# Order of loads and work, shared copies, and router columns merged with base columns in a decoder layer

**Profiler page.** One profiled execution on the slowest core, in us unless ns is written; L12 is line 12 of the kernel. 1 busy time (PEld: TensorE's weight loads), 2 busy tenths in 40 slices (PEclk: granted clock), 3 DMA queues, 4 the chain that ended last, 5 costly groups with the idle time before them and its releaser, 6 DMA issues.

```text
span 145.0 us, 2442 instructions; the slowest of 8 cores (143.9 to 145.0 us)
## 1 busy us (share of the span) xinstructions
PE 138.0 (95%) x846; PEld 120.2 (83%) x846; DVE 115.5 (80%) x167; ACT 99.9 (69%) x201; POOL 4.4 (3%) x14
## 2 busy tenths in 40 slices
PE   3999997999999999999999999999999999999981
PEld 3997695998888889888899898998888888788970
DVE  0072533889799999999967999999999999992882
ACT  3060120285685999999999998699999999960210
POOL 3010000400000000000000000000000000000100
PEclk9999999999999999999999999999999999999997
DMA  4899999999999999999999999999999990000002
GB/s 105 224 272 337 311 332 349 389 303 330 353 341 339 358 332 350 355 326 353 328 314 317 330 327 323 336 373 326 335 326 356 348 317 41 0 0 5 2 0 72
DMA packets 7501, 39.25 MB, mean 271 GB/s; under 512 B 961, under 2 KB 1217, under 8 KB 3394
## 3 DMA queue, kind: packets, MB, share of 16 engines
q1 hardware_dynamic: 7346, 38.97, 80.3%
q10 hardware_dynamic: 144, 0.13, 0.3%
HBM read 38.84 MB, written 0.26 MB: 270 GB/s over the span
## 4 chain that ended last, share of the span: by engine, by line
PE 77%; DMA 11%; DVE 4%; SPq 4%; issue 1%; POOL 0%; DVEq 0%; ACT 0%
PE bank L384 17%; PE bank L386 17%; PE bank L385 17%; DMA wo<-in_w_o 11%; PE bank L466 7%; PE bank L390 6%; PE bank L520 5%; PE bank L506 5%; SPq L307 1%; PE bank L448 1%; SPq L303 1%; PE bank L565 1%; SPq L321 1%; DVE acc L781 1%; DVE rows L792 1%
## 5 line engine op out<-in xcount | busy, mean ns | idle before, releaser
L809 DVE TENSOR_TENSOR w_lo<-w,w_hi 128x1024 fp32r<-128x1024 f32 x52 | 61.6, 1219 | 2.1 <-ACT w_hi L652 1.9
L652 ACT CAST w_hi<-w 128x1024 fp32r<-128x1024 f32 x52 | 52.9, 1048 | 8.2 <-DMA w<-in_weights 8.2
L466 PE MATMUL bank<-ctx,w 128*128 128x128 f32 x192 | 23.3, 275 | 0.0
L466 PEld LDWEIGHTS bank<-ctx,w 128*128 128x128 f32 x192 | 22.5, 192 | 0.6 <-issue 0.5
L384 PE MATMUL bank<-w_hi,ctx_hi 128*128 128x512 f32 x40 | 16.6, 414 | 0.0
L386 PE MATMUL bank<-w_hi,ctx_lo 128*128 128x512 f32 x40 | 15.7, 393 | 0.0
L385 PE MATMUL bank<-w_lo,ctx_hi 128*128 128x512 f32 x40 | 15.6, 390 | 0.0
L384 PE MATMUL bank<-w_hi,ot_hi 128*128 128x512 f32 (+1 forms) x36 | 14.0, 390 | 0.0
L386 PE MATMUL bank<-w_hi,ot_lo 128*128 128x512 f32 (+1 forms) x36 | 13.3, 369 | 0.0
L385 PE MATMUL bank<-w_lo,ot_hi 128*128 128x512 f32 (+1 forms) x36 | 13.3, 369 | 0.0
L384 PE MATMUL bank<-w_hi,rows_t_hi 128*128 128x512 f32 x32 | 13.3, 415 | 0.0
(11 more groups left out here) (145 smaller groups left out, 213.0 us busy)
## 6 DMA issues: line engine op xcount, KB each, us to landing
w<-in_weights SPq DMA_DIRECT2D x31, 1024.0 KB, 18.4
bias<-in_pos_bias SPq DMA_DIRECT2D x8, 256.0 KB, 18.2
w<-in_weights SPq DMA_DIRECT2D x2, 512.0 KB, 7.6
ffn<-in_w_base SPq DMA_DIRECT2D x1, 1024.0 KB, 18.0
qkv<-in_w_qkv SPq DMA_DIRECT2D x2, 384.0 KB, 7.8
ffn<-in_w_routed SPq DMA_DIRECT2D x1, 272.0 KB, 19.4
x_rows<-in_x SPq DMA_DIRECT2D x1, 256.0 KB, 5.8
ctx<-in_ctx_t SPq DMA_DIRECT2D x1, 256.0 KB, 6.5
```

Source lines behind the costliest of these rows:

```text
L466: ins = pe.matmul(to[:, cols(m)], slot_raw[s][:, at:at + P], ctx_raw[:, cols(c)], start=c == 0 and m == 0, stop=c == KC - 1, skip_group_ch ...
L652: act.copy(slot_hi[j % HI_SLOTS][:, at], slot_raw[i % SLOTS][:, at]).then_inc(hi_ready, 1)
L809: dve.tensor_tensor(slot_lo[i % SLOTS][:, at], slot_raw[i % SLOTS][:, at], slot_hi[j % HI_SLOTS][:, at].bitcast(F32), ALU.subtract).then_i ...
```

**Old kernel.**

- Time, median of 3 runs (lowest, highest): 146.68 us (146.44, 146.68)
- Profiled execution: its time, its span on the slowest core: 146.78 us, 145.0 us
- Spans of the 8 cores: 143.9 to 145.0 us
- Busy: PE, PEld, DVE, ACT, POOL: 138.0, 120.2, 115.5, 99.9, 4.4 us
- Moved by DMA, mean rate: 39.25 MB, 271 GB/s
- DMA rate from 4 to 8 us of the span: 236 GB/s
- Granted TensorE clock: full in 39 of 40 slices, 0.7 in the last

**Task.**

```python
x = x + attn(layernorm(x), Wqkv, bqkv, Wo, bo)        # x (8, 128, 512); one head of 128
h = layernorm(x)
q = rmsnorm(h, ln_weight) @ w_q.T                     # 32 heads of 128: w_q (4096, 512)
k, v = ctx @ w_k.T, ctx @ w_v.T                       # ctx (8, 128, 512)
s = where(mask, q @ k.T + position_bias, -inf)        # per head, no scale
s = where(mask, softmax(s), 0)
x = x + (h + (s @ v) @ w_out.T)                       # w_out (512, 4096)
y = layernorm(x)
gates = top2_normalised(softmax(y @ router_W.T))      # 8 experts
x = x + y @ base_W.T + 2 * sum_e gates_e * (y @ lora_A_e) @ lora_B_e    # rank 16
```

**Modification.** The output weights of the own attention are loaded first and the mask and first bias later; K0 still comes in two halves, after x and the QKV weights. V0 becomes the fourth piece, and the lists of all engines are ordered anew; the set of native pieces is K0, K1, K2, K4, K6, K7 instead of K0, K1, K2, K3, K5, K6. Copies of K and Q products are divided between ScalarE and VectorE. Warm-up matmuls read a tile of zeros that VectorE writes, instead of the identity from GpSimd. The router and adapter columns (136) are multiplied in one pass together with the first 136 base columns; the other 376 base columns form one pass. The output is stored as columns 136 to 511 and 0 to 135. The ring of attention outputs has three buffers instead of four.

```diff
-    "K0 K1 K2 K3 V0 Q0 Q1 Q2 K4 Q3 Q4 Q5 V1 V2 V3 K5 V4 Q6 O0 O1 K6 V5 K7 Q7 O2 V6 O3 O4 V7 O5 O6 O7 "
+    "K0 K1 K2 V0 Q0 Q1 Q2 V1 Q3 Q4 K3 Q5 K4 O0 V2 K5 V3 V4 K6 O1 V5 Q6 Q7 K7 V6 V7 O2 O3 O4 O5 O6 O7 "
...
-DIRECT = {("K", 0), ("K", 1), ("K", 2), ("K", 3), ("K", 5), ("K", 6)}
+DIRECT = {("K", 0), ("K", 1), ("K", 2), ("K", 4), ("K", 6), ("K", 7)}
...
-TAKEN_BY = {piece: "dve" if piece in DIRECT else "act" for piece in PRODUCTS}
+DIRECT_BY_DVE = {("K", 1), ("K", 7)}
+TAKEN_BY = {piece: "dve" if piece in DIRECT_BY_DVE else "act" for piece in PRODUCTS}
...
 TURN = {piece: t for t, piece in enumerate(TURNS)}
+KEPT_BY_ACT = {("K", 3), ("Q", 2), ("Q", 3), ("Q", 5), ("Q", 7)}
+KEPT_BY = {piece: "act" if piece in KEPT_BY_ACT else "dve" for piece in TURNS}
...
-OT_RING = 4
+OT_RING = 3
...
 ORDER = {
     "sp": [
-        "first.0 x ctx given qkv.0 qkv.1 bias.0 first.1 piece.1 mask piece.2 wo piece.3 piece.4 piece.5 piece.6",
-        "piece.7 bias.1 piece.8 piece.9 piece.10 bias.2 piece.11 piece.12 piece.13 piece.14 piece.15 piece.16",
-        "bias.3 piece.17 piece.18 ffn.0 bias.4 piece.19 ffn.1 piece.20 piece.21 bias.5 piece.22 ffn.2 piece.23",
-        "bias.6 piece.24 piece.25 piece.26 piece.27 piece.28 bias.7 piece.29 piece.30 piece.31",
+        "wo x given.0 qkv.0 mask qkv.1 first.0 ctx first.1 piece.1 piece.2 piece.3 piece.4 piece.5 piece.6 bias.0",
+        "piece.7 bias.1 piece.8 piece.9 piece.10 piece.11 piece.12 piece.13 bias.2 piece.14 bias.3 piece.15",
+        "piece.16 piece.17 piece.18 piece.19 ffn.0 bias.4 piece.20 piece.21 bias.5 piece.22 ffn.1 ffn.2 bias.6",
+        "piece.23 piece.24 piece.25 piece.26 piece.27 bias.7 piece.28 piece.29 piece.30 piece.31",
     ],
...
     "pe": [
-        "warm_up.9 warm_up.10 project.K.0.0 own_rows project.K.0.1 warm_up.5 own_qkv spread_rows own_turn_qk",
-        "project.K.0.2 own_scores project.K.0.3 project.K.1.0 own_turn project.K.1.1 own_weigh project.K.1.2",
-        "own_out project.K.1.3 project.K.2.0 project.K.2.1 project.K.2.2 project.K.2.3 cross_rows project.K.3.0",
-        "project.K.3.1 project.K.3.2 project.K.3.3 project.V.0.0 project.V.0.1 project.V.0.2 project.V.0.3",
...
+        "warm_up.9 warm_up.14 own_rows warm_up.4 own_qkv spread_rows own_turn_qk project.K.0.0 own_scores",
+        "project.K.0.1 project.K.0.2 own_turn project.K.0.3 own_weigh project.K.1.0 own_out project.K.1.1",
+        "project.K.1.2 project.K.1.3 project.K.2.0 project.K.2.1 project.K.2.2 cross_rows project.K.2.3",
+        "project.V.0.0 project.V.0.1 project.V.0.2 project.V.0.3 project.Q.0.0 project.Q.0.1 project.Q.0.2",
+        "project.Q.0.3 warm_up.2 project.Q.1.0 turn.Q.0 project.Q.1.1 project.Q.1.2 scores.0 project.Q.1.3",
...
+        "project.O.5.3 project.O.6.0 project.O.6.1 project.O.6.2 project.O.6.3 sum_columns ffn",
     ],
...
     "act": [
-        "ctx given_high own_rows own_turn_qk own_exp own_turn own_weigh high.0.0 cross_rows high.0.1 high.1.0",
-        "high.1.1 high.2.0 take.V.0 high.2.1 take.Q.0 high.3.0 high.3.1 take.Q.1 high.4.0 high.4.1 take.Q.2",
...
+        "given_high own_rows ctx own_turn_qk own_exp own_turn take.K.0 own_weigh high.0.0 high.0.1 cross_rows",
+        "take.K.2 high.1.0 high.1.1 take.V.0 high.2.0 high.2.1 take.Q.0 high.3.0 high.3.1 take.Q.1 high.4.0",
+        "high.4.1 exp.0 take.Q.2 high.5.0 high.5.1 keep.Q.2 normalise.0 high.6.0 high.6.1 take.V.1 turn_probs.0",
...
     "dve": [
-        "own_norm ctx_low given_low own_qkv bias_x mask bias_mask.0 own_top keep.K.0 own_inverse own_out keep.K.1",
-        "cross_norm keep.K.2 low.0.0 cross_low low.0.1 keep.K.3 low.1.0 low.1.1 low.2.0 low.2.1 bias_mask.1",
-        "keep.Q.0 low.3.0 low.3.1 keep.Q.1 low.4.0 low.4.1 scores.0 keep.Q.2 low.5.0 low.5.1 inverse.0",
...
+        "zeros own_norm given_low mask own_qkv bias_x ctx_low own_top own_inverse own_out keep.K.1 cross_norm",
+        "low.0.0 low.0.1 cross_low low.1.0 low.1.1 low.2.0 low.2.1 keep.Q.0 low.3.0 low.3.1 bias_mask.0 scores.0",
+        "keep.Q.1 low.4.0 low.4.1 inverse.0 bias_mask.1 low.5.0 low.5.1 scores.1 low.6.0 low.6.1 low.7.0 low.7.1",
...
-        ROUTED_BANK, FFN_BANK = PRODUCT_BANK[0], (PRODUCT_BANK[1], SCORES)
+        ROUTED_BANK, BASE_BANK = PRODUCT_BANK
+
+        OUT_PART = ((BASE_BANK, slice(0, C - ROUTED), slice(ROUTED, C)),
+                    (ROUTED_BANK, slice(ROUTED, 2 * ROUTED), slice(0, ROUTED)))
...
-            sp.dma_start(out[:, 0:C // 2], acc[:, 0:C // 2]).then_inc(out_stored[0], 16)
+            sp.dma_start(out[:, ROUTED:C], acc[:, ROUTED:C]).then_inc(out_stored[0], 16)
...
-                pe.wait_ge(ident_ready, 1)
+                pe.wait_ge(zeros_ready, 1)
                 for _ in range(n):
-                    pe.matmul(WARM[:, 0:P], ident[:, :], ident[:, :], start=True, stop=True)
+                    pe.matmul(WARM[:, 0:P], mid[:, :], mid[:, :], start=True, stop=True)
...
-                after(pe, turn_copied, t - 1)
+                if t >= 2:
+                    pe.wait_ge(turn_copied[KEPT_BY[TURNS[t - 2]]], KEPT_AS[TURNS[t - 2]])
...
+                def routed_and_base(part, c):
+
+                    first = part[:, ROUTED * c:ROUTED * (c + 1)]
+                    away = BASE_AT + C * c - ROUTED * c
+                    return bass.AP(first.tensor, first.offset, [list(first.ap)[0], [away, 2], [1, ROUTED]])
+
                 def routed_half(h):
-                    at = [slice(PIECE + ROUTED * c, PIECE + ROUTED * (c + 1)) for c in range(KC)]
-                    to = ROUTED_BANK[:, 0:ROUTED]
+                    to = ROUTED_BANK[:, 0:2 * ROUTED]
                     pe.wait_ge(rows_t_hi_ready, 2 + h)
                     for c in (2 * h, 2 * h + 1):
                         for part in ffn_s:
-                            pe.matmul(to, rows_t[0][:, cols(c)], part[:, at[c]], start=c == 0 and part is ffn_s[0],
-                                      stop=False, skip_group_check=True)
+                            pe.matmul(to, rows_t[0][:, cols(c)], routed_and_base(part, c),
+                                      start=c == 0 and part is ffn_s[0], stop=False, skip_group_check=True)
                     pe.wait_ge(rows_t_lo_ready, 2 + h)
                     for c in (2 * h, 2 * h + 1):
-                        ins = pe.matmul(to, rows_t[1][:, cols(c)], ffn_s[0][:, at[c]], start=False, stop=c == KC - 1,
-                                        skip_group_check=True)
+                        ins = pe.matmul(to, rows_t[1][:, cols(c)], routed_and_base(ffn_s[0], c), start=False,
+                                        stop=False, skip_group_check=True)
                     return ins
 
                 def base(c):
-                    for h, to in enumerate(FFN_BANK):
-                        at = slice(C * c + C // 2 * h, C * c + C // 2 * (h + 1))
-                        three_pass(to[:, 0:C // 2], [t[:, cols(c)] for t in rows_t], [t[:, at] for t in ffn_s],
-                                   c == 0, False)
+                    at = slice(BASE_AT + C * c + ROUTED, BASE_AT + C * (c + 1))
+                    three_pass(BASE_BANK[:, 0:C - ROUTED], [t[:, cols(c)] for t in rows_t], [t[:, at] for t in ffn_s],
+                               c == 0, False)
...
-                lora_b = [[part[:, FFN_AT[3] + C // 2 * h:FFN_AT[3] + C // 2 * (h + 1)] for part in ffn_s]
-                          for h in range(2)]
+                lora_b = [[part[:, LORA_B_AT + at.start:LORA_B_AT + at.stop] for part in ffn_s]
+                          for bank_, in_bank, at in OUT_PART]
...
+            def keep(kind, g):
+                act.wait_ge(turned, TURN[kind, g] + 1)
+                after(act, scores_done, g - (1 if kind == "Q" else KV_RING - 1))
+                to = qt[g % 2] if kind == "Q" else kt[g % KV_RING]
+                act.copy(to[:, :], TURN_BANK[TURN[kind, g] % 2][:, :]).then_inc(turn_copied["act"], 1)
...
-                act.dma_start(out[:, C // 2:C], acc[:, C // 2:C]).then_inc(out_stored[1], 16)
+                act.dma_start(out[:, 0:ROUTED], acc[:, 0:ROUTED]).then_inc(out_stored[1], 16)
...
-                for h in range(2):
-                    at = cols(h, C // 2)
+                for h, (of, in_bank, at) in enumerate(OUT_PART):
                     dve.wait_ge(ffn_done, h + 1)
-                    dve.scalar_tensor_tensor(out=acc[:, at], in0=FFN_BANK[h][:, 0:C // 2], scalar=rstd[:, 0:1],
+                    dve.scalar_tensor_tensor(out=acc[:, at], in0=of[:, in_bank], scalar=rstd[:, 0:1],
                                              in1=acc[:, at], op0=ALU.mult, op1=ALU.add).then_inc(result_ready, 1)
```

More of the change, by code:

```diff
@@ L48 @@
 TURN = {piece: t for t, piece in enumerate(TURNS)}
+KEPT_BY_ACT = {("K", 3), ("Q", 2), ("Q", 3), ("Q", 5), ("Q", 7)}
+KEPT_BY = {piece: "act" if piece in KEPT_BY_ACT else "dve" for piece in TURNS}
+KEPT_AS = {piece: [p for p in TURNS if KEPT_BY[p] == KEPT_BY[piece]].index(piece) + 1 for piece in TURNS}
 SLOTS = 8
@@ L52 @@
 KV_RING = 5
-OT_RING = 4
+OT_RING = 3
```

(124 more changed lines are left out.)

1 line of the change is left out of this document (removed), and 51 rows, old and new, of the table ORDER.

**Forecast.** The tensor engine was taken as the bound in the middle, from 60 to 100 us. Head 1.4 us, less 0.25 us filler, plus tail 0.4 us: about 1.6 us off 146.68, so 145.1 us, range 143.9 to 146.5.

**Effect.** Run time stayed within half a per cent, up by 0.33%.

The changed kernel takes 147.1 us (median of 11 runs, 146.71 to 147.35) against 146.44 us of the kernel before (11 runs made beside them); the ratio is 1.0033 with a 95% interval of 1.0019 to 1.0047. By the ratio it is slower by about 0.5 us where 1.6 us less were forecast. The mean span of a core agrees: 144.66 us over the changed kernel's 11 runs, 144.23 us over 32 runs of the kernel before that were made beside the first four experiments. A few runs of every set took about 163 to 166 us, with a lower granted clock on part of the chip, and ratios and mean spans leave them out.

The account below looks back on a forecast made before the run.

Parts of the forecast that it names:

- 1.15 us from the head: Head: 1.4 us sooner from earlier x and output weights, less 0.25 us for the new filler of two.
- 0.4 us from the tail: Tail: saves one chunk's 0.2 us, 0.1 us in adapter products, 0.1 us of the last sum's 0.48 us.
- The middle neither gains nor loses: Middle: tensor engine busy without a gap from 60 to 100 us, work nearly whole, so no change by itself.
- The head's 1.4 us: Head: last own product near 19.5 us instead of 22.98, 3.5 us sooner, less 2.1 us, about 1.4 us net.
- the forecast's 2.1 us: Head: at the last own product five K chunks of about 1.06 us are done instead of seven.
- the 1.1 us forecast: Head: with only 256 KB ahead of x instead of 512 KB, x lands about 1.1 us sooner.
- The filler: Head sum: the new filler of two takes 0.25 us back.
- The tail's sign: Tail: about 0.4 us saved, the router's four passes taking no more than 0.42 us with 272 columns instead of 136.
- 0.5 us as forecast: Tail: three base matmuls of 376 columns take 0.5 us a chunk, against six of 256 columns at 0.12 us each.
- The rival: V0 fourth: split pieces wanted 4 us earlier during VectorE's own-attention norm; two or three 1 us waits, 147.3 us; slower: 0.10.

Follow-up runs that it names:

- the first four experiments: Changed kernel with ten warm-ups for 14 (1.0013); no filler, Q0 before K2's copy (1.0024); old tail (1.0012); these three together (0.9962); ratios to kernel before.

**Why the forecast of 1.6 us less was wrong.**

**The main cause.** The forecast had 1.15 us from the head (1.4 us less 0.25 us for the filler) and 0.4 us from the tail. Neither came. The new head (own attention's output weights and x loaded first, 23 warm-ups ahead of the own rows, K0 later) did gain TensorE time, 0.89 us at the start of V0, the first split piece, on the median core; but of this 0.05 us was left at the column sums, the products with ones that open the tail. The tail, with the router's columns merged with base columns, costs 0.3 to 0.4 us: from the column sums to the end it takes 13.98 to 14.08 us in four traces with the merged columns, and 13.63 to 13.71 us in six of seven with the old tail. Putting the old tail back took the ratio from 1.0033 to 1.0012. So the tail is most of the 0.5 us lost against the kernel before. Head and tail together are 1.9 us of the 2.1 us between forecast and result; the rest is not located.

**"The middle neither gains nor loses" failed.** Its evidence was TensorE busy without a gap from 60 to 100 us. That is true after the change too, and does not show that time saved ahead of it arrives. In the changed kernel 0.84 us went between V0 and the column sums. Q0 began with a wait of about 0.35 us, because ScalarE now copies K2's product before it rounds Q0's first half; with the order of these two exchanged V0 to Q0 took 2.87 us instead of 3.22 us. From Q0 on 0.45 us more went: 0.36 us is the filler and 0.09 us the rest. None of it shows as a wait for a load there: although the DMA share is 0.99 or 1.00 from 8 to 100 us, before and after, at about 334 GB/s, ScalarE waited for weights on none of the eight cores between V0 and the column sums, and TensorE's only wait was the one at Q0 (waits over 0.15 us). The Trainium skill, page "HBM Reference", section "Specifications (TRN2)", gives about 358 GB/s for a core when both cores of a pair stream. The trace stays below it, 334 GB/s at a full share, so the measured rate decides. And the gain can arrive: with four warm-ups fewer, no filler, the two ScalarE steps exchanged and the old tail, 1.19 us of 1.60 us gained at V0 were left at the column sums, and the ratio was 0.9962.

In the piece order of the kernel before it is otherwise. With the new head there, and the first bias loaded right behind K0, the ratio was 0.9986, not told from no change: V0's matmuls started 1.39 us sooner, its data landed when they always had, ScalarE waited 2.55 us for weights instead of 1.28 us, and the column sums came only 0.35 us sooner. That the loads hold it there is argued from these waits and not shown by a run of its own.

**The late bias was not priced.** The forecast did not mention that the first bias now lands behind piece 6 and that the mask is added to it just ahead of the first scores. On the kernel before, this move alone made the ratio 1.0042; it took VectorE work of 0.69 us out of a head where VectorE idles and put it where TensorE waits for VectorE. That cost 0.5 us ahead of the column sums; another 0.36 us in that run's tail is unexplained. In the changed kernel, whose VectorE has 4 us less to do, it was not undone alone, and its share there stays open: on the first chip no more than 0.1 us of the middle is left for it. On a second chip VectorE waited up to 2.5 us for a later bias, near 60 us, and on one core TensorE waited 0.95 us for VectorE at 89 us.

**The head's 1.4 us was 0.7 us too much.** The start of own attention's last product was read from the slowest core of the kernel before (22.98 us); there it waited 1.02 us for its weights, on one other core 0.3 us and on the rest not at all, and the median core was at 22.23 us. The move was 2.64 us and not 3.5 us; less 1.95 us for two K chunks not yet done (the forecast's 2.1 us counted overlapping durations), that is 0.69 us at this product. And x landed 2 us sooner, more than the 1.1 us forecast, but 23 warm-ups stood in front: on seven cores rows ready at 6.6 to 7.3 us were turned at 7.8 to 8.8 us. On the one core where x landed late (6.03 us) the own projection started at 10.61 us, as on the two where it landed at 4.6 and 4.7 us. With four warm-ups fewer it started at 9.94 us.

**The filler**, two more warm-up matmuls behind Q0, was forecast at 0.25 us and took 0.36 us, but it mostly covers a wait: without it about 0.1 us came back.

**The tail's sign was wrong.** The forecast took the router's passes as free when they grow from 136 to 272 columns. The pass itself is nearly free, 0.125 us instead of 0.11 us. But the base chunk ahead, 0.5 us as forecast instead of 0.7 us, no longer covers ScalarE's copy of the turned rows: the weight load for the router's passes sat idle 0.26 us for it, the four took 0.70 us instead of 0.42 us, and what the base chunk saved was gone when the router's result came (6.73 us after the column sums, before 6.64 us). Past that point the split of 376 and 136 columns is worse than two halves of 256: the adapter's passes take 1.09 us up to the last sum instead of 0.87 us, the first part of that sum takes 0.61 us instead of 0.48 us, and the first store is issued 4.64 us behind the router's result instead of 4.36 us.

**The rival** named was two or three waits of 1 us, because split pieces are wanted sooner while VectorE still works for own attention. One wait of 0.35 us came, at Q0, and it stood behind ScalarE's copy of K2's product. That the rival's 147.3 us lies near the measured 147.1 us is luck.

**What to carry to other kernels.**

A TensorE that is busy all the time does not prove that time saved ahead of it will arrive, and a DMA share of 1.00 does not prove that it will be lost. Look at what the engine that prepares the pieces waits for: in the changed kernel on the first chip ScalarE never waited for weights from V0 on, and the loss lay in the order of its own steps and in the filler; with the new head on the old piece order it did wait for weights, and the gain mostly went. Before cheap work such as a mask addition is moved later, look where its engine idles; 0.7 us that were free in the head cost 0.5 us behind it. When the last operation is cut in two parts, the part that the chain meets first should not be the larger one, and landmarks should be compared as medians over cores, since the slowest core may have waited for something of its own.

**What was unexpected of the hardware.**

Matmuls of the same form ran slower in the first microseconds although the profile's granted clock is 1.00 throughout the head. The timeline in stretches of 1 us shows it: changed kernel, core 0 (PE busy with its count of matmul records, clock, DMA share, GB/s),

```profile
4.00:5.00 1.00, 1.00 (x6) 1.00 0.77 90
5.00:6.00 1.00, 1.00 (x7) 1.00 0.51 139
6.00:7.00 1.00, 1.00 (x11) 1.00 0.90 276
```

and core 6, where the rise comes between 4 and 5 us:

```profile
4.00:5.00 1.00, 1.00 (x9) 1.00 0.80 125
5.00:6.00 1.00, 1.00 (x11) 1.00 0.82 218
```

So a fixed count of warm-ups ends at a different time on each core. The Trainium skill, page "TensorE: Matmul & The Clock Gate", section "What's actually happening", says that warming up is a matter of time and not of a number of matmuls, and that the moment differs from run to run; the trace agrees that the moment varies, here from core to core between 4 and 7 us, and does not tell time and number apart. The clock column does not show it.

The stream's rate differs by chip: 333 to 335 GB/s from 8 to 100 us on average over the cores on the first and third, 328 GB/s on the second, where the mean span of a core was 145.8 us for the changed kernel and 144.9 us for the kernel before. The slower stream went with a larger loss of the changed kernel (ratio 1.0084 instead of 1.0033).
